# Input statistics five batches ahead, query norm in another place, paired powers, and the residual scaled in the expert stage

### What is the reference?

```python
def _layernorm(x, axis=-1, eps=1e-05):
    m = jnp.mean(x, axis=axis, keepdims=True)
    v = jnp.var(x, axis=axis, keepdims=True)
    return (x - m) / jnp.sqrt(v + eps)

# attention: 16 heads of 8, keys and values are the halves of memory
logits = einsum('bhqd,bhkd->bhqk', Q * 8 ** -0.5, K) + b + MASK_VALUE * (1 - valid)
att = einsum('bhqk,bhkd->bhqd', softmax(logits), V)

# experts: 16, of which each token uses its best 4
xn = xf * rsqrt(mean(xf * xf) + EPS) * norm_scale
vals, idx = top_k(xn @ wg + bg, 4);  gate_full = softmax(vals) spread over the 16
h = xn @ w1 + b1;  a = minimum(h[..., ::2], 7);  b = clip(h[..., 1::2], -7, 7)
y = (a * sigmoid(1.702 * a) * (b + 1)) @ w2 + b2
ffn = xf + sum over e of y * gate_full

x = x + tanh(g_xattn) * att(ctx, _layernorm(x))
x = x + tanh(g_ffn) * ffn(_layernorm(x))
```

### Which lines change?

The input statistics are taken five batches ahead and not three, and stand with the query norm behind the row shift, before the copy of the shifted queries. The query variances and their powers are done for two batches at a time. The token variance is one column and not two, and so is its power. The scale and bias of the residual are computed for four batches at a time on GpSimd in the expert stage, from a power of their own, and ScalarE applies them in place behind experts 12 to 15 of each group. The attention's result is written to `res` and not to a ring of two. Core of the diff:

```diff
         b2l = sb("b2l", [2 * E, D], F16)
 
         st1 = ring("st1_", [S, 6])
-        mv1 = ring("mv1_", [S, 2])
-        rs1 = ring("rs1_", [S, 2])
+        mv1 = sb("mv1", [S, B, 2])
+        rs1 = sb("rs1", [S, 2, B])
         qf = ring("qf", [S, D])
         qst = ring("qst", [S, H, ROWS], F16)
         kst = ring("kst", [S, H, ROWS], F16)
...
         prob = ring("prob", [S, NB, NB, S])
         pvs = sb("pvs", [S, 2, S])
         rden = ring("rden", [S, H])
-        x1s = ring("x1s", [S, D])
         st2 = ring("st2_", [S, 6])
-        mv2 = ring("mv2_", [S, 2])
-        v2 = ring("v2_", [S, 2])
-        rs2 = ring("rs2_", [S, 2])
-        rescale = ring("rescale", [S, 2])
+        mv2 = sb("mv2", [S, B, 2])
+        rs2 = sb("rs2", [S, 2, B])
+        ln2 = sb("ln2", [S, 2, B])
+        rescale = sb("rescale", [S, 3, B])
         xn = ring("xn", [S, D])
         xnT = ring("xnT", [D, S])
 
...
             nc.gpsimd.affine_select(out=idf[:, :], in_=idf[:, :], compare_op=ALU.not_equal, fill=1.0, base=0,
                                     pattern=[[-1, S]], channel_multiplier=1).then_inc(id_ready, 1)
 
-            def query_scale(b, par):
-
-                pool.wait_ge(var1_ready, b + 1)
-                nc.gpsimd.tensor_tensor(rs1[par][:, 1:2], rs1[par][:, 0:1], neg_half[:, 0:1], ALU.pow).then_inc(rs1_ready, 1)
-
-            def norms(b, par):
+            def query_scales(pair):
+
+                r = slice(2 * pair, 2 * pair + 2)
+                pool.wait_ge(var1_ready, pair + 1)
+                nc.gpsimd.tensor_tensor(rs1[:, 1, r], rs1[:, 0, r], neg_half[:, 0:2], ALU.pow).then_inc(rs1_ready, 1)
+
+            def norms(b):
 
                 pool.wait_ge(var2_ready, b + 1)
-                nc.gpsimd.tensor_tensor(rs2[par][:, :], v2[par][:, :], neg_half[:, :], ALU.pow).then_inc(rs2_ready, 1)
-
-            def rescaling(b, par):
-
-                count = value(pool, b + 1)
-                pool.wait_ge(tg_ready, 1)
-                pool.wait_ge(rs2_ready, count)
-                nc.gpsimd.tensor_scalar(rescale[par][:, 0:1], rs2[par][:, 0:1], tg[:, 1:2], 1.0, ALU.mult, ALU.add)
-                nc.gpsimd.tensor_scalar(rescale[par][:, 1:2], mv2[par][:, 0:1], rs2[par][:, 0:1], neg_tg[:, :],
-                                        ALU.mult, ALU.mult).then_inc(rescale_ready, 1)
+                nc.gpsimd.tensor_tensor(rs2[:, 1, b:b + 1], rs2[:, 0, b:b + 1], neg_half[:, 0:1], ALU.pow).then_inc(rs2_ready, 1)
+
+            def rescaling(n):
+
+                r = slice(GROUP * n, GROUP * n + GROUP)
+                steps = 3 * n
+                nc.gpsimd.tensor_scalar(ln2[:, 0, r], mv2[:, r, 1], EPS, None, ALU.add).then_inc(ln2_step, 1)
+                pool.wait_ge(ln2_step, steps + 1)
+                nc.gpsimd.tensor_tensor(ln2[:, 1, r], ln2[:, 0, r], neg_half[:, :], ALU.pow).then_inc(ln2_step, 1)
+                pool.wait_ge(ln2_step, steps + 2)
+                nc.gpsimd.tensor_scalar(rescale[:, 0, r], ln2[:, 1, r], tg[:, 1:2], 1.0, ALU.mult, ALU.add)
+                nc.gpsimd.tensor_tensor(rescale[:, 2, r], ln2[:, 1, r], mv2[:, r, 0], ALU.mult).then_inc(ln2_step, 1)
+                pool.wait_ge(ln2_step, steps + 3)
+                nc.gpsimd.tensor_scalar(rescale[:, 1, r], rescale[:, 2, r], neg_tg[:, :], None, ALU.mult).then_inc(rescale_ready, 1)
 
             def query_lo(b, par):
                 pool.wait_ge(qhi_ready, b + 1)
...
                 nc.gpsimd.tensor_tensor(w1l[:, at(e, 2 * I)], w1s[e % 2][:, :], w1h[:, at(e, 2 * I)],
                                         ALU.subtract).then_inc(w1lo_ready, 1)
 
-            for b in range(2):
-                query_scale(b, b)
+            query_scales(0)
             for b in range(2):
                 query_lo(b, b)
 
...
                 pool.wait_ge(sel_step, m + 1)
                 nc.gpsimd.affine_select(out=sel[:, :, :], in_=sel[:, :, :], compare_op=ALU.not_equal, fill=1.0, base=-m * E,
                                         pattern=[[-1, E], [0, I]], channel_multiplier=1).then_inc(sel_step, 1)
-            query_scale(2, 0)
+            query_scales(1)
 
             def step(b, half, par, exists):
                 if exists(-2):
-                    norms(b - 2, par)
+                    norms(b - 2)
                 if exists(2):
                     query_lo(b + 2, par)
-                if exists(-2):
-                    rescaling(b - 2, par)
                 if exists(-3):
                     tokens_lo(b - 3, 1 - par)
-                if exists(3):
-                    query_scale(b + 3, 1 - par)
+                if par == 0 and exists(5):
+                    query_scales(half + 2)
                 if at_step(b, B + 1):
                     for e in range(EARLY_EXPERTS // 2):
                         expert_lo(e)
...
                                             ALU.subtract).then_inc(hidl_ready, 1)
                     if first and e + EARLY_EXPERTS < E:
                         expert_lo(e + EARLY_EXPERTS)
+                    if e == 4:
+                        if first:
+                            pool.wait_ge(tg_ready, 1)
+                            pool.wait_ge(mv2_ready, B)
+                        rescaling(n)
 
             run_groups(pool, group, lambda n: None)
 
...
                 nc.scalar.activation(xh[:, at(b, S)], p_xnT, ACT.Copy, scale=ns[:, 0:1]).then_inc(xh_ready, 1)
                 nc.scalar.activation(xnT[par][:, :], p_xnT, ACT.Copy, scale=ns[:, 0:1]).then_inc(xnT_ready, 1)
 
-            def residual(b, par):
-
-                act.wait_ge(rescale_ready, b + 1)
-                nc.scalar.activation(res[:, at(b)], x1s[par][:, :], ACT.Identity, scale=rescale[par][:, 0:1],
-                                     bias=rescale[par][:, 1:2]).then_inc(res_ready, 1)
+            def residual(b):
+
+                act.wait_ge(rescale_ready, b // GROUP + 1)
+                nc.scalar.activation(res[:, at(b)], res[:, at(b)], ACT.Identity, scale=rescale[:, 0, b:b + 1],
+                                     bias=rescale[:, 1, b:b + 1]).then_inc(res_ready, 1)
 
             def exponentials(part):
 
...
                         tokens(b - 3, 1 - par)
                     if i == 2 and exists(-1):
                         evacuate_pv(b - 1)
-                    if i == 3 and exists(-2):
-                        residual(b - 2, par)
                 if at_step(b, B):
                     exponentials(0)
                 if at_step(b, B + 1):
...
                         hidden_hi(n - 1, E - 1)
                     if first and e + EARLY_EXPERTS < E:
                         expert_hi(e + EARLY_EXPERTS)
+                    if E - GROUP <= e:
+                        if e == E - GROUP and first:
+                            act.wait_ge(xn_ready, B)
+                        residual(n * GROUP + e - (E - GROUP))
 
             def tail(n):
                 hidden_hi(n, E - 1)
...
                 count = value(dve, b + 1)
                 dve.wait_ge(dve_const, 1)
                 dve.wait_ge(st1_ready, count)
-                nc.vector.bn_aggr(mv1[par][:, :], st1[par][:, :]).then_inc(mv1_ready, 1)
-
-            def query_variance(b, par):
-                dve.wait_ge(mv1_ready, b + 1)
-                nc.vector.tensor_scalar(rs1[par][:, 0:1], mv1[par][:, 1:2], EPS, float(DH), ALU.add, ALU.mult).then_inc(var1_ready, 1)
+                nc.vector.bn_aggr(mv1[:, b, :], st1[par][:, :]).then_inc(mv1_ready, 1)
+
+            def query_variances(pair):
+                r = slice(2 * pair, 2 * pair + 2)
+                dve.wait_ge(mv1_ready, r.stop)
+                nc.vector.tensor_scalar(rs1[:, 0, r], mv1[:, r, 1], EPS, float(DH), ALU.add, ALU.mult).then_inc(var1_ready, 1)
 
             def normalise(b, par):
 
-                dve.wait_ge(rs1_ready, b + 1)
+                dve.wait_ge(rs1_ready, b // 2 + 1)
                 if not early(b, 2):
                     dve.wait_ge(q_ready, b - 1)
-                nc.vector.tensor_scalar(qf[par][:, :], xall[:, at(b)], mv1[par][:, 0:1], rs1[par][:, 1:2],
+                nc.vector.tensor_scalar(qf[par][:, :], xall[:, at(b)], mv1[:, b, 0:1], rs1[:, 1, b:b + 1],
                                         ALU.subtract, ALU.mult).then_inc(qf_ready, 1)
 
             def token_norm(b, par):
...
                 dve.wait_ge(rs2_ready, b + 1)
                 if not early(b, 2):
                     dve.wait_ge(xnT_done, b - 1)
-                nc.vector.tensor_scalar(xn[par][:, :], x1s[par][:, :], mv2[par][:, 0:1], rs2[par][:, 1:2],
+                nc.vector.tensor_scalar(xn[par][:, :], res[:, at(b)], mv2[:, b, 0:1], rs2[:, 1, b:b + 1],
                                         ALU.subtract, ALU.mult).then_inc(xn_ready, 1)
 
             def keys_lo(b, par):
...
             def add_attention(b, par):
 
                 dve.wait_ge(att_ready, b + 1)
-                if not early(b, 2):
-                    dve.wait_ge(res_ready, b - 1)
```

(45 more changed lines are left out.)

### What did one profiled run look like?

How to read it: one execution, slowest core, us unless ns; L and a number is a source line. 1 busy time by engine, 2 the same in 40 slices (tenths; PEclk the granted TensorE clock), 3 DMA queues, 4 the chain that set the end, 5 groups by cost and what they waited for, 6 DMA issues and landing times.

```text
span 290.1 us, 5882 instructions
## 1 busy us (share of the span) xinstructions
PE 243.2 (84%) x1978; PEld 131.1 (45%) x1978; DVE 247.5 (85%) x648; ACT 186.5 (64%) x378; POOL 136.7 (47%) x188
## 2 busy tenths in 40 slices
PE   0558778878889897856699999999999999999992
PEld 0345455555556664534234344444444444444430
DVE  5867888999998887486999999899998999989981
ACT  3457777888887876536889866556564565645551
POOL 2941333444443332236277775545554455444641
PEclk9999777777775757555999999999999999999998
DMA  3558700000000000000000000010000100001001
GB/s 74 171 144 260 232 1 2 3 3 0 2 3 2 1 2 0 2 1 0 0 2 1 1 2 1 0 38 0 1 0 3 36 0 0 2 0 37 2 0 36
DMA packets 10445, 7.77 MB, mean 27 GB/s; under 512 B 1664, under 2 KB 9904, under 8 KB 10416
## 3 DMA queue, kind: packets, MB, share of 16 engines
q1 hardware_dynamic: 9840, 7.39, 8.9%
q10 hardware_dynamic: 576, 0.01, 0.1%
HBM read 6.35 MB, written 1.05 MB: 26 GB/s over the span
## 4 chain that ended last, share of the span: by engine, by line
PE 60%; DVE 26%; issue 7%; POOL 4%; DMA 1%; ACT 1%; POOLq 0%; DVEq 0%
PE bank L960 11%; PE bank L962 11%; PE bank L961 11%; PE bank L874 6%; PE bank L827 4%; PE bank L838 4%; DVE bank L576 4%; PE bank L983 4%; DVE bank L794 3%; DVE gated L798 3%; PE bank L848 3%; DVE q2T L624 2%; PE bank L883 2%; DVE x1s L603 2%; DVE bank L595 2%
## 5 line engine op out<-in xcount | busy, mean ns | idle before, releaser
L357 POOL TENSOR_TENSOR hidl<-hid,hidh 128x512 f16<-128x512 f32 x64 | 74.1, 1158 | 65.7 <-ACT hidh L493 65.7
L507 ACT ACTIVATE silu<-bank,b1a 128x512 f32<-128x512 f32 x64 | 43.7, 683 | 40.3 <-PE bank L962 40.0
L794 DVE TENSOR_SCALAR bank<-bank,b1b 128x512 f32<-128x512 f32 x64 | 48.3, 754 | 6.0 <-PE bank L962 3.7
L960 PE MATMUL bank<-xh,w1h 128*128 128x512 f16 x128 | 49.0, 383 | 3.0 <-DVE hid L803 2.4
L402 ACT ACTIVATE prob<-bank 128x512 f32<-128x512 f32 x64 | 38.0, 594 | 17.7 <-PE bank L859 17.4
L961 PE MATMUL bank<-xh,w1l 128*128 128x512 f16 x128 | 48.8, 381 | 0.0
L962 PE MATMUL bank<-xl,w1h 128*128 128x512 f16 x128 | 48.8, 381 | 0.0
L493 ACT ACTIVATE hidh<-hid 128x512 f16<-128x512 f32 x64 | 40.2, 629 | 12.1 <-DVE hid L803 11.3
L576 DVE TENSOR_REDUCE bank<-bank 128x4 f32<-128x512 f32 x64 | 44.0, 693 | 3.3 <-PE bank L838 3.1
L803 DVE SCALAR_TENSOR_TENSOR hid<-bank,gated 128x512 f32<-128x512 f32 x64 | 44.3, 692 | 2.2
L798 DVE SCALAR_TENSOR_TENSOR gated<-silu,bank 128x512 f32<-128x512 f32 x64 | 43.3, 676 | 0.0
(11 more groups left out here) (120 smaller groups left out, 408.7 us busy)
## 6 DMA issues: line engine op xcount, KB each, us to landing
call<-in_ctx_dram SPq DMA_DIRECT2D x16, 128.0 KB, 2.1
w1f<-in_L_ffn_w_dram SPq DMA_DIRECT2D x1, 2048.0 KB, 9.2
xall<-in_x_dram SPq DMA_DIRECT2D x16, 64.0 KB, 2.1
out_dram<-outb SPq DMA_DIRECT2D x4, 256.0 KB, 2.6
b2r<-in_L_ffn_b_dram SPq DMA_DIRECT2D x2, 8.0 KB, 3.0
len_i<-in_itok_Bx_dram ACTq DMA_DIRECT2D x1, 8.0 KB, 3.1
kb<-in_L_xattn_b_dram ACTq DMA_DIRECT2D x1, 0.5 KB, 3.2
gx<-in_g_xattn_dram ACTq DMA_DIRECT2D x1, 0.5 KB, 4.0
```

Source lines behind the costliest of these rows:

```text
L357: nc.gpsimd.tensor_tensor(hidl[e % HID_SLOTS][:, :], hid[e % 2][:, :], hidh[e % HID_SLOTS][:, :], ALU.subtract).then_inc(hidl_ready, 1)
L507: nc.scalar.activation(silu[e % 2][:, :], p_ha[e % 2][:, :], ACT.Silu, bias=b1a[:, e:e + 1], scale=ALPHA / W_SCALE).then_inc(silu_ready, 1)
L794: nc.vector.tensor_scalar(p_hb[par][:, :], p_hb[par][:, :], b1b[:, e:e + 1], W_SCALE * (1.0 - LIMIT), ALU.add, ALU.max).then_inc(lin_ready, 1)
L960: nc.tensor.matmul(dst, wh, ah, start=start, stop=False)
```

### How long did it take before?

| | before |
|---|---|
| median of 3 runs (lowest to highest) | 292.76 us (292.0 to 293.51) |
| the profiled execution: its own time, its span | 291.93 us, 290.1 us |
| busy: TensorE, VectorE, ScalarE, GpSimd | 243.2, 247.5, 186.5, 136.7 us |
| 24 to 90 us: TensorE, VectorE, ScalarE, GpSimd busy of 66 us; granted clock | 53.47, 58.34, 52.02, 25.06; 0.76 |
| 90 to 110 us, of 20 us | 17.95, 17.06, 16.00, 7.60; 0.59 |
| 190 to 240 us, of 50 us | 50.00, 46.90, 28.51, 26.48; 1.00 |

### What did the forecast say?

It took the attention stage as decisive, VectorE and TensorE handing work to and fro in steps of about 6.8 us. Chiefly 1.3 us from steps and 0.2 to 0.3 us at stage end: 292.76 - 1.5 = 291.3 us, range 288.9 to 293.7.

### Faster or slower?

The kernel now needs 0.63% more time.

| | before | after |
|---|---|---|
| median of 20 runs (lowest to highest) | 293.5 us (291.61 to 294.64) | 295.21 us (293.17 to 296.68) |
| the profiled execution: its own time, its span | 291.93 us, 290.1 us | 295.06 us, 293.3 us |
| busy: TensorE, VectorE, ScalarE, GpSimd | 243.2, 247.5, 186.5, 136.7 us | 250.5, 249.5, 186.7, 128.6 us |

The ratio of after to before is 1.0063, with a 95% interval of 1.004 to 1.0087: the kernel became slower by about 1.7 us, where 1.5 us less was forecast. Of the 3.9 us between the forecast of 291.3 us and the 295.21 us, 0.7 us is the kernel before itself: 292.76 us as the median of three runs, 293.5 us of twenty. The two profiled executions lie 3.2 us apart in their spans.

What follows compares the result with a forecast made beforehand.

Steps and rivals of the forecast that it cites:

- The start gains some VectorE work, about 0.1 us.: At the kernel's start: the change was said to gain some VectorE work there, about 0.1 us.
- Together that is about 0.1 us a step over 13 steps: 1.3 us.: Attention steps: moving input statistics and query norm into VectorE's idle time saves about 0.1 us a step, 1.3 us over 13.
- The hole in VectorE that the change filled: Attention step: VectorE idles 0.47 us before copying the shifted queries; statistics (0.28 us) and query norm (0.33 us) were to fit.
- VectorE waits for a subtraction only two experts on, with about 2 us to spare. I take 0 for that.: Expert stage: GpSimd's five small operations a group, about 2 us, overrun its 0.68 us hole but cost 0.
- One column in place of two, for the last batches, should give 0.2 to 0.3 us.: End of attention stage: the token norm's 0.81 us wait for GpSimd's power shrinks with a narrower power, gaining 0.2 to 0.3 us.
- The other side named in the forecast: Expert stage: GpSimd's late subtractions delay VectorE's third pass 0.7 us in each of four groups, giving 294.1 us; slower: 0.12.

### Why was the prediction wrong?

**The main cause.** The start of the attention stage became 1.47 us longer: the first query norm waited for a pair of batches in place of one (0.86 us), and a variance over two columns that lasted 1.99 us beside GpSimd's selection, with a wider power behind it, brought the rest. The first expert group got a new wait of 0.78 us. That is 2.25 us together, where the forecast had a gain of 0.1 us for the first and nothing for the second. The attention steps, which were to gain 1.3 us, lost 1.06 us in the profiled pair from batch 1's copy to batch 15's (0.09 + 0.97), with TensorE at the low clock in more of them. As no variant was timed, all this rests on one trace of each kernel.

**"The start gains some VectorE work, about 0.1 us."** This step failed: it counted VectorE's work and not whom the work waits for. It measured a loss of 1.47 us, in two parts.

- 0.86 us: the powers were joined in pairs, so batch 0's query norm had to wait for batch 1's statistics and for a power of two columns. Before, batch 0's variance was ready at 5.89 us plus 0.15, GpSimd's power began at 6.20 us and the norm at 6.81 us. After, the pair's variance came at 6.58 us, the power at 6.90 us for 0.73 us, and the norm at 7.67 us, with VectorE idle for 0.79 us. Joining two items saved instructions and delayed the first one, and here the pipeline's start waited for the first one.
- The rest, 0.61 us: the variance of batches 2 and 3 is one instruction over 128x2 elements. It lasted from 15.41 to 17.40 us, and GpSimd's second selection over 128x2048 elements from 15.38 to 17.38 us. The seven other such variances have a median of 0.16 us. The shifted queries' copy came 1.6 us late behind it, but most of that was hidden. In both kernels the next query norm needs GpSimd's power, and that power stands behind the selections: before, VectorE sat idle for 1.47 us after its copy until 17.08 us, and after, the norm came at 18.24 us. These 1.16 us are the 0.86 us from above, 0.16 us of the wider power (0.71 and not 0.55 us) and 0.14 us by which the late variance held that power back. Another 0.29 us came because TensorE had got the shifted queries late, so that VectorE waited 0.21 us for its next reduction. So the long instruction cost about 0.4 us, and the wider power 0.16 us.

That the variance lasted as long as the selection is measured; that its two columns were the reason is not shown. The one-column form of the kernel before ran 0.14 us from 14.36 to 14.50 us, which is between the two selections (the first ends at 14.38 us, the second begins at 14.52 us). What did run beside a selection at its usual length were reductions, statistics, moments, 128x16 instructions that read a bank, and the copy out of a bank (0.42 us at 15.18 us in the kernel before).

The Trainium skill, "SBUF — State Buffer", section "Who interferes with whom", says that VectorE's copy, cast and tensor_scalar in a two-port mode take a port pair that they share with GpSimd, and whoever comes second is blocked for the whole instruction. The trace agrees for this tensor_scalar, which came 0.03 us behind the selection and ended 0.02 us behind its end.

The Trainium skill, "VectorE: DVE Perf Modes", section "What auto-detection actually checks", gives the condition: one source, source and destination in SBUF, and outermost dimensions that are both even or equal. The variance over two columns meets it, but no trace names the mode that an instruction ran in. A copy of 128x128 float16 elements inside SBUF meets it too, and at 39.32 us of the kernel after it ran its usual 0.18 us inside a GpSimd power of 38.89 to 39.60 us. There the page's rule did not hold, and the measurement decides: the blocking is seen here for a selection and not for every GpSimd instruction.

**"Together that is about 0.1 us a step over 13 steps: 1.3 us."** This step failed too. The size was right where TensorE's clock was high for part of the step, and zero elsewhere. Two steps with the same products (0.64 and 0.85 us, granted clock 0.76) took 6.67 us before and 6.55 us after, 0.12 us less. Steps with both products at the low clock took 7.05 us in both kernels, one of 6.98 us apart. There TensorE sets the pace: the last of the four reductions waited for it 0.28 us before and 0.51 us after, and started 5.13 us after the copy in both. The hole in VectorE that the change filled is not the limit in such a step. From batch 3's copy to batch 15's there are 12 steps. Before, 10 of them had a first product at the high clock; after, 4 had. So the stretch took 82.55 us after and 81.58 us before, 0.97 us more and not 1.2 us less. As an estimate, 10 steps of 6.55 us and 2 of 7.05 us, the step times of after in the split of before, would make 79.6 us, 2.0 us less than before. By this estimate it is the low clock that, in this pair, turned the gain into a loss. Why the clock differs is open: the new order may cause it, or it may vary from run to run. The forecast took the share of high clock from before as given, and did not name it as a term.

**"VectorE waits for a subtraction only two experts on, with about 2 us to spare. I take 0 for that."** The subtraction was late by little: VectorE's third pass of expert 7 came 0.83 us behind the second and not 0.71 us, and this was hidden by the wait that follows. The step missed that GpSimd in the first group has a second task between the subtractions, splitting the weights of later experts, and that ScalarE waits for it, since the staging buffer of the weights has two slots. The scaling held GpSimd for 2.4 us (156.56 to 158.94), against about 2 us estimated. The weight split behind it came about 2.1 us late, ScalarE sat idle for 1.50 us at 160.76 us, and expert 8 followed expert 7 by 3.58 us and not by 2.80 us: 0.78 us. Between the first three outputs, where no weights are split, the distance is 35.61 us in both kernels, so there the term is 0 as forecast.

**"One column in place of two, for the last batches, should give 0.2 to 0.3 us."** The size was right and did not reach the time. Counted from attention added, the last token norm began 0.23 us earlier: 0.16 us of the shorter wait (0.65 and not 0.81 us) and 0.07 us of the narrower variance. But the norm took 0.20 us longer (0.54 and not 0.34 us) beside GpSimd's token subtraction, and a cast that took 0.26 us before took 0.61 us after, beside GpSimd's weight split, which had moved earlier with the residual gone from ScalarE. So from attention added to expert 0 the stretch grew by 0.32 us. The 0.43 us gained just ahead of it are for the most part one wait of the kernel before, 0.46 us ahead of batch 14's token moments. They started 0.75 us after their statistics, against 0.40 us in the two steps ahead of it and 0.39 us at that place of the kernel after. What caused that wait is not known, so it is not counted as a gain of the change.

**The other side named in the forecast** was GpSimd's late subtractions in all four groups, 0.7 us each. The loss at GpSimd's scaling came once, in the first group, and by another wait. The third pass was held back once, by 0.12 us.

**The sum.** 1.47 + 0.09 + 0.97 - 0.43 + 0.32 - 0.04 + 0.78 = 3.16 us in the pair of executions: the start, the steps from batch 1 to 3, those to batch 15, the last steps of the stage, the way to expert 0, experts 0 to 7, expert 8. The medians differ by 1.71 us, the lowest times of the two kernels by 1.56 us and the highest by 2.04 us, and the two losses outside the clock's reach, 1.47 and 0.78 us, make 2.25 us, so in a typical pair the rest gives about half a microsecond back, if both losses come in every run. That is a difference of two measurements with a spread of some 3 us each, and is no more than an estimate. The forecast's own terms add up to 1.6 to 1.7 us (0.1, 1.3, and 0.2 to 0.3), of which it took 1.5.

### What carries over to other kernels?

Before you join small operations into pairs, ask which item the pipeline's start waits for, and leave the first ones single. A VectorE instruction of 0.16 us can last 2 us beside a long GpSimd instruction, so look at what GpSimd does at that very time, and at what the delay would have waited for anyway. Work that goes into an engine's hole has to be checked against every consumer of that engine in that stretch, and the first pass of a loop can have a consumer that the later passes lack.

### What did the runs show of the hardware that was not expected?

- A VectorE tensor_scalar on 128x2 float32 elements, both sides in SBUF, took 1.99 us while GpSimd ran a selection over 128x2048 elements, and 0.16 us at the median elsewhere.
- TensorE's clock did not follow from the work of a step alone. With nearly the same instructions in a step, the first weighted values ran at the high level in 10 of 12 steps before and in 4 of 12 after. A step cost 7.05 us at the low level, and 6.55 us with a high stretch (after).
- Over the 20 runs of the kernel after, a higher recorded mean clock goes with a longer time (0.848 with 293.92 to 294.56 us, 0.942 with 296.65 and 296.68 us; correlation 0.91). In the profiled execution the record shows 1.00 from 35 to 57 us while the products there take 1.08 us, which is the low level. So the record of the clock was not reliable in that stretch, and the durations are the better witness; that runs with such a stretch are those that stayed low longest would fit, and is not shown.
